# Windowed attention in blocks of two steps: both steps' scores ahead of their values and transposes

### Which function is being tuned?

```python
xn = layernorm(x)                                    # (4, 2048, 512)
# attention: RMS norm, 16 heads of 32, windows of 128 with the window before
q, k, v = split(rmsnorm(xn) * g @ Wqkv, 3)
scores = einsum('bhnqd,bhnkd->bhnqk', q, k_ext) * scale   # k_ext, v_ext: window before + own window, 256 keys
mask = (j > i) & (j <= i + 128)                      # the first window of a sequence: own keys alone
p = softmax(where(mask, scores, min))
attn = xn + (einsum('bhnqk,bhnkd->bhnqd', p, v_ext)) @ Wo
# experts: two of 128 for each token, capacity 128, weights (128, 512, 512)
y = g1 * (buf @ we)[idx1] + g2 * (buf @ we)[idx2]
out = x + attn + y
```

### Which lines change?

Two steps make a block. TensorE issues the scores of steps s+2 and s+3 together, into two halves of the score buffer (each head has 512 columns, of which each step takes 256), and waits for free score space only at the first; then values of s-2, transposes of s, values of s-1, transposes of s+1, and then the two to four units of the block in a row. SCHEDULE has four entries in place of eight: the output product of the pair's previous tile now stands between keys' and queries' units, and the last two queries' units stand ahead of the values' unit. GpSimd scales the second step, masks both, and scales the next block's first step at the end. ScalarE's exponentials of the first step are cut in two with one unit's read between; VectorE combines expert rows ahead of the two merges, and reads its units partly in the next block. No arithmetic is added or left out.

```diff
@@ -212,7 +212,7 @@
         banks += [ctx.enter_context(nc.psum_tensor(f"bank{k}", [P, 512], F32)) for k in range(4, 8)]
 
         t_ps, logit_ps, pos_ps, table_ps, count_ps, y_ps = banks[0:2], banks[2:4], banks[4:6], banks[6], banks[7], banks[2:4]
-        prev_ps, cur_ps = score_ps[:, :, 0:P], score_ps[:, :, P:2 * P]
+        prev_ps, cur_ps = ([score_ps[:, :, c:c + P] for c in (k * P, (k + 2) * P)] for k in range(2))
         pT_ps, o_ps, unit_ps = banks[4], banks[5], banks[6:8]
 
 
@@ -510,40 +510,42 @@
             gather(1, 0, 0)
 
             def gather_body(i):
-                for j in range(TB):
-                    n, a = i * TB + j, j % 2
-                    for grp in range(4):
-                        mask_probs(n * 4 + grp, grp)
-                        if not (is_last(i, NB) and j == TB - 1 and grp == 3):
-                            scale_probs(n * 4 + grp + 1, grp + 1)
-                        if not (is_last(i, NB) and j == TB - 1):
-                            if grp in (0, 1):
-                                gather(grp, n + 1, 1 - a)
-                            if grp == (3 if a else 2):
-                                change_values(n + 1, (j + 1) % TB)
-                        if j == 1 and grp == 2 and not is_last(i, NB):
+                for h in range(2):
+                    pair = i * 2 + h
+                    for k in range(4):
+                        step, a = pair * 8 + 2 * k, k // 2
+                        n, end = pair * 2 + a, is_last(i, NB) and h == 1
+                        scale_probs(step + 1, 1)
+                        mask_probs(step, 0)
+                        mask_probs(step + 1, 1)
+                        if not (end and a == 1):
+                            gather(k % 2, n + 1, 1 - a)
+                        if k == 1:
+                            change_values(pair * 2 + 1, 2 * h + 1)
+                        if k == 3 and not end:
+                            change_values(pair * 2 + 2, (2 * h + 2) % 4)
+                        if k == 2 and h == 0 and not is_last(i, NB):
                             carry_keys(i)
+                        if not (end and k == 3):
+                            scale_probs(step + 2, 0)
 
             repeated(pool, NB, gather_body)
 
 
 
         SCHEDULE = [
-            [("kq", 0, 0), ("kq", 0, 1)],
-            [("wo", 1, 0)],
-            [("kq", 0, 2), ("kq", 0, 3)],
-            [("kq", 1, 0), ("kq", 1, 1)],
-            [("kq", 1, 2), ("kq", 1, 3)],
-            [("wo", 0, 0)],
-            [("v", 0, 0)],
-            [("v", 1, 0)],
+            [("kq", 0, 0), ("kq", 0, 1), ("kq", 0, 2), ("kq", 0, 3)],
+            [("kq", 1, 0), ("wo", 1, 0), ("kq", 1, 1)],
+            [("kq", 1, 2), ("kq", 1, 3), ("v", 0, 0)],
+            [("wo", 0, 0), ("v", 1, 0)],
         ]
 
         UNITS = [u for step in SCHEDULE for u in step]
 
-        PROJECTION = [u for u in UNITS if u[0] in ("kq", "v")]
+        PROJECTION = [u for u in UNITS if u[0] == "kq"] + [u for u in UNITS if u[0] == "v"]
         FIRST_V = 8
         assert len(UNITS) == 12 and PROJECTION[FIRST_V] == ("v", 0, 0)
+        assert UNITS[10:] == [("wo", 0, 0), ("v", 1, 0)]
 
         def unit_exists(unit, i, h):
 
@@ -731,20 +733,21 @@
                     if h == 0:
                         wait(pe, carried, i)
 
-                wait(pe, score_read, step)
+                if s % 2 == 0:
+                    wait(pe, score_read, step)
                 keys = slice((2 * h + a) * P, (2 * h + a + 2) * P)
                 for hh in range(4):
                     rows_h = slice(32 * hh, 32 * hh + 32)
-                    ins = mm(score_ps[:, hh, 0:2 * P], q_sb[rows_h, h, grp, a * P:(a + 1) * P], k_sb[rows_h, grp, keys],
+                    ins = mm(score_ps[:, hh, (s % 2) * 2 * P:(s % 2 + 1) * 2 * P], q_sb[rows_h, h, grp, a * P:(a + 1) * P], k_sb[rows_h, grp, keys],
                              start=True, stop=True, tile_position=(32 * hh, 0))
                 ins.then_inc(score_done, 1)
 
             def values(i, h, s):
 
-                if s == -1:
+                if s < 0:
                     if is_first(i) and h == 0:
                         return
-                    i, h, s = (i, 0, 7) if h == 1 else (i - 1, 1, 7)
+                    i, h, s = (i, 0, s + 8) if h == 1 else (i - 1, 1, s + 8)
                 step, a, grp = (i * 2 + h) * 8 + s, s // 4, s % 4
                 n = (i * 2 + h) * 2 + a
                 slot = 2 * h + a
@@ -788,7 +791,6 @@
                     pe.wait_ge(init3, 2)
                     pe.wait_ge(y_copied, E)
                     scores(0, 0, 0)
-                elif u == FIRST_V + 1:
                     scores(0, 0, 1)
                 run_units([(u, unit)], -1, 1, -1)
 
@@ -798,16 +800,20 @@
                         held[u % 2] = unit_consumed(UNITS[u], i * 2 - 1)
                 for h in range(2):
                     pair, u = i * 2 + h, 0
-                    for s in range(8):
-                        units = list(enumerate(SCHEDULE[s], u))
-                        if not (is_last(i, NB) and h == 1 and s >= 6):
+                    for k in range(4):
+                        s = 2 * k
+                        if not (is_last(i, NB) and h == 1 and k == 3):
                             scores(i, h, s + 2)
+                            scores(i, h, s + 3)
+                        values(i, h, s - 2)
+                        probs_transposed(i, h, s)
                         values(i, h, s - 1)
-                        probs_transposed(i, h, s)
-                        run_units(units, pair, h, i)
-                        u += len(SCHEDULE[s])
+                        probs_transposed(i, h, s + 1)
+                        run_units(list(enumerate(SCHEDULE[k], u)), pair, h, i)
+                        u += len(SCHEDULE[k])
 
             repeated(pe, NB, body)
+            values(NB - 1, 1, 6)
             values(NB - 1, 1, 7)
             unit = ("wo", 1, 0)
             wait(pe, *held[0])
@@ -975,18 +981,20 @@
             def v_slot(pair, a):
                 return 2 * (1 - h_now[0]) + a
 
-            def exps(i, h, s):
+            def exps(i, h, s, heads):
                 if s >= 8:
                     i, h, s = (i, 1, s - 8) if h == 0 else (i + 1, 0, s - 8)
                 step = (i * 2 + h) * 8 + s
                 wait(act, nmx_made, step + 1)
 
-                wait(act, pT_done, step - 1)
-                for hh in range(4):
+                if heads[0] == 0:
+                    wait(act, pT_done, step - 1)
+                for hh in heads:
                     ins = sc.activation(probs[:, s % 2, hh * P:(hh + 1) * P], merged[:, s % 2, hh * P:(hh + 1) * P], ACT.Exp,
                                         bias=nmx[:, s % 2, hh:hh + 1],
                                         accum_out=psum_row[:, s % 2, hh:hh + 1])
-                ins.then_inc(probs_made, 1)
+                if heads[-1] == 3:
+                    ins.then_inc(probs_made, 1)
 
             routed(act)
             for a in range(2):
@@ -995,35 +1003,44 @@
             h_now[0] = 1
             for u, unit in enumerate(PROJECTION):
                 if u in (FIRST_V, FIRST_V + 1):
-                    exps(0, 0, u - FIRST_V)
+                    exps(0, 0, u - FIRST_V, range(4))
                 read_unit(unit, u, -1)
             for a in range(2):
                 round_xT(a, 1, 0)
             residual(0, 0, 0)
 
+            ACT_READS = [(0, 2), (0,), (0, 2), (1,)]
+
             def body(i):
                 for h in range(2):
                     h_now[0] = h
                     pair, u = i * 2 + h, 0
-                    for s in range(8):
-                        if s == 0 and not (is_first(i) and h == 0):
+                    for k in range(4):
+                        s = 2 * k
+                        units = [(unit, u + c) for c, unit in enumerate(SCHEDULE[k]) if c in ACT_READS[k] and unit_exists(unit, i, h)]
+                        u += len(SCHEDULE[k])
+                        copy_pT(i, h, s)
+                        if k in (1, 3) and not is_last(i, NB):
+                            round_xT(k // 2, pair + 2, i + 1)
+                        if k == 1:
+                            residual(pair * 2 + 1, 2 * h + 1, i)
+                        if k == 3 and not (is_last(i, NB) and h == 1):
+                            residual(pair * 2 + 2, (2 * h + 2) % 4, i + h)
+                        copy_pT(i, h, s + 1)
+                        if k == 0 and not (is_first(i) and h == 0):
                             read_o(pair * 2 - 1)
-                        if s == 4:
+                        if k == 2:
                             read_o(pair * 2)
-                        copy_pT(i, h, s)
-                        units = list(enumerate(SCHEDULE[s], u))
-                        u += len(SCHEDULE[s])
-                        if s in (1, 5) and not is_last(i, NB):
-                            round_xT(s // 4, pair + 2, i + 1)
```

(92 more changed lines are left out.)

### What does the profiler show before the change?

How to read it: one execution, slowest core, us unless ns; L and a number is a source line. 1 busy time by engine, 2 the same in 40 slices (tenths; PEclk the granted TensorE clock), 3 DMA queues, 4 the chain that set the end, 5 groups by cost and what they waited for, 6 DMA issues and landing times.

```text
span 1925.0 us, 45098 instructions
## 1 busy us (share of the span) xinstructions
PE 1842.1 (96%) x14372; PEld 1315.6 (68%) x14372; DVE 1242.0 (65%) x2452; ACT 999.0 (52%) x3199; POOL 1057.3 (55%) x1178
## 2 busy tenths in 40 slices
PE   6777999999999998999999999999999999999996
PEld 5665555554555556777787777778778777777874
DVE  7997232223111117878878878878878778787774
ACT  6986231111111116666666666666666666666664
POOL 2223322222322307777777776776777777776775
PEclk9999999999999999999999999999999999999998
DMA  8994899999999941212212121221211222121120
GB/s 314 349 396 174 335 404 402 407 401 388 402 408 400 401 195 61 73 62 88 66 59 91 61 66 65 82 71 56 91 60 65 78 69 71 60 87 62 63 67 28
DMA packets 113563, 340.59 MB, mean 177 GB/s; under 512 B 14064, under 2 KB 14064, under 8 KB 97136
## 3 DMA queue, kind: packets, MB, share of 16 engines
q1 hardware_dynamic: 74608, 239.37, 32.9%
q0 software_dynamic: 20480, 67.13, 10.3%
q10 hardware_dynamic: 18432, 33.56, 4.5%
HBM read 256.12 MB, written 83.89 MB: 177 GB/s over the span
## 4 chain that ended last, share of the span: by engine, by line
PE 37%; POOL 28%; issue 26%; DVE 6%; ACT 1%; POOLq 1%; DVEq 0%; DMA 0%; ACTq 0%
PE score_ps L677 23%; POOL probs L477 15%; PE bank L698 6%; POOL rows L503 6%; POOL v_change L488 3%; PE score_ps L668 3%; POOL pT_prev L482 3%; PE bank L770 1%; PE score_ps L738 1%; DVE bn L1039 1%; PE bank L760 1%; POOLq L39 1%; POOL slot_now L501 1%; DVE idx L1087 1%; DVE top L1082 1%
## 5 line engine op out<-in xcount | busy, mean ns | idle before, releaser
L986 ACT ACTIVATE probs<-merged,nmx 128x128 f32<-128x128 f32 x1024 | 399.2, 391 | 166.2 <-DVE nmx L1320 164.4
L677 PE MATMUL score_ps<-wexp,xT 128*128 128x512 f32 x1024 | 464.6, 597 | 5.6 <-DVE xT L1219 5.6
L482 POOL TENSOR_TENSOR pT_prev<-pT_all,keep_prev 128x512 f32<-128x512 f32 x256 | 299.2, 1169 | 224.1 <-ACT pT_all L965 219.9
L477 POOL TENSOR_TENSOR probs<-probs,rsum 128x512 f32<-128x512 f32 x256 | 340.7, 1331 | 44.6 <-DVE rsum L1329 44.6
L1219 DVE COPY xT<-score_ps 128x512 f32<-128x512 f32 x128 | 88.3, 691 | 378.9 <-PE score_ps L668 378.7
L677 PEld LDWEIGHTS score_ps<-wexp,xT 128*128 128x128 f32 x1024 | 187.6, 193 | 192.3 <-issue 188.1
L698 PE MATMUL bank<-xT_hi,wqkv_hi 128*128 128x256 f32 x1024 | 301.7, 295 | 3.5 <-DVE xT_lo L1298 2.9
L905 ACT ACTIVATE ysb<-score_ps 128x512 f32<-128x512 f32 x128 | 76.3, 596 | 421.3 <-PE score_ps L677 421.3
L698 PE MATMUL bank<-xT_lo,wqkv_hi 128*128 128x256 f32 x1024 | 291.3, 284 | 0.0
L698 PE MATMUL bank<-xT_hi,wqkv_lo 128*128 128x256 f32 x1024 | 290.5, 284 | 0.0
L965 ACT ACTIVATE pT_all<-bank 128x512 f32<-128x512 f32 x256 | 153.2, 598 | 234.3 <-PE bank L770 233.8
(11 more groups left out here) (158 smaller groups left out, 3159.5 us busy)
## 6 DMA issues: line engine op xcount, KB each, us to landing
wexp<-in_L_ffn_we SPq DMA_DIRECT2D x128, 1024.0 KB, 8.0
yb_rows<-ysb ACTq DMA_DIRECT2D x128, 256.0 KB, 7.8
x<-in_L_attn_x SPq DMA_DIRECT2D x64, 256.0 KB, 4.9
xT_tiles<-ysb SPq DMA_DIRECT2D x64, 256.0 KB, 4.9
xT<-xT_tiles SPq DMA_DIRECT2D x32, 512.0 KB, 4.4
acc<-in_L_attn_x SPq DMA_DIRECT2D x64, 256.0 KB, 4.6
out<-acc SPq DMA_DIRECT2D x64, 256.0 KB, 2.0
xa_rows<-rows SPq DMA_DIRECT2D x32, 256.0 KB, 5.9
```

What stands on the lines that cost most here:

```text
L477: gp.tensor_tensor(part, part, rsum[:, s % 2, :].unsqueeze(2).to_broadcast([P, 4, P]), ALU.mult).then_inc(probs_scaled, 1)
L482: gp.tensor_tensor(pT_prev[:, s % 2, :], pT_all[:, s % 2, :], keep_prev[:, :], ALU.mult).then_inc(pT_made, 1)
L677: ins = mm(y_ps[b % 2][:, :], rowsT[:, b % 2, k, :], wexp[:, b, k, :], start=(k == 0), stop=(k == KT - 1))
L986: ins = sc.activation(probs[:, s % 2, hh * P:(hh + 1) * P], merged[:, s % 2, hh * P:(hh + 1) * P], ACT.Exp, bias=nmx[:, s % 2, hh:hh + 1], ...
```

### How fast was the old version?

| what | value |
|---|---|
| median of 3 runs | 1929.61 us (1927.92 to 1929.9) |
| profiled execution | 1926.73 us, its span 1925.0 us |
| busy share of the span: PE, DVE, ACT, POOL | 96%, 65%, 52%, 55% |
| busy in the attention stage, in tenths (PE, DVE, ACT, POOL) | 9, 7 to 8, 6, 7 |
| granted TensorE clock | 9 in tenths (90% or more) in all slices but the last, 8 there |
| score matmul (L738), mean | 427 ns, x2048 |
| transpose (L770), mean | 287 ns |
| merge on DVE: copy, predicated copy, maximum | 690, 743, 686 ns |
| combine on DVE (L1341) | 1.30 us at 1407.82 |
| exponentials of a step on ACT (four, 1403.96 to 1405.61) | 1.65 us |

### What was predicted before the run?

The prediction took TensorE to bound the attention stage: net about 0.22 us saved in a block of 9.3, times 128 blocks, 28 us, less 5 us given back by other engines, for 1906 us, between 1884 and 1938.

### What happened to the run time?

The edit hardly moved the run time (+0.49%).

The changed kernel takes 1938.31 us (1937.99 to 1938.95, 5 runs) beside 1929.76 us (1927.92 to 1931.3, 5 runs) for the kernel before: a ratio of 1.0049, 95% interval 1.0037 to 1.006. The granted TensorE clock is 0.99 in both.

The account below looks back on a forecast made before the run.

Parts of the forecast that it names:

- switches between kinds of matmul: On TensorE inside a step: scores to values 0.33 us, values to transposes 0.20, units to scores 0.37; two switches halved in number.
- Scores of two steps together: TensorE's scores in a block: the second scores add about 0.45 us where one step takes 0.64, saving about 0.2.
- One switch fewer from units: TensorE, units to scores: one switch goes in each block, saving about 0.1 us more in the matmuls themselves.
- The new switch: TensorE, from transposes to values in each block: a new cost put at 0.05 to 0.1 us.
- The feared wait: Third unit waits 0.4 us per block for ScalarE's read, 51 us, giving 1953 us; chance of any slower result 0.21.
- The other engines give some back: GpSimd, VectorE and ScalarE loops nearly as long as the block, and the third unit's wait, give back 5 us.

### Why was the prediction wrong?

The forecast was 1906 us, 24 under the kernel before. Measured were 1938.3, which is 8.6 over the kernel before.

**The main cause.** The prediction added up switches between kinds of matmul and had no term for the time from one step's transposes to the next step's. That is the step that failed. TensorE's transposes of both steps use one PSUM bank. In the new order they would start 1.16 us apart by TensorE's own work (0.59 us from transposes to values, 0.57 from values to transposes), but through the bank it takes 1.44 us: transposes, ScalarE's 0.60 us copy out of the bank, transposes. So the second transposes come 0.28 us late in each of 128 blocks of two steps, 36 us by these starts; the profile itself puts down 0.21 us of it as a wait for the copy (22.6 us in 106 waits, in a stretch of a thousand us). Before, a whole step of 4.6 us lay between two transposes.

Three runs show it. With both values moved ahead, so that nothing stands between the two transposes, their distance stayed 1.43 us, and the kernel took 1993.3 us. With ScalarE's copy of the first step halved (half of its heads left out), the second transposes came 0.21 us earlier in a block. The kernel took 1903.0 us in place of 1927.7 when this was tried without VectorE's cap, the extra minimum that a quarter of the merges have. And with the first transposes ahead of both values, so that two steps' values fill the time, the wait was gone, and the kernel took 1911.8 us; this order also has one switch fewer. The wait on the copy stands in the program (the transposes wait for all earlier copies); the prediction never put its duration beside the new distance. The Trainium skill (PSUM — Partial Sum Buffer, "PSUM bank collisions raise a hardware error") says that two engines may not touch one bank in the same partitions at once, whatever the columns, so the transposes cannot start on a part of the bank already copied; no run here tries that.

**The savings were there, and larger than forecast.** Scores of two steps together save 0.21 us a block (10.31 to 8.61 us in a round of eight blocks), put at 0.2. One switch fewer from units (the twelve-matmul products that fill the rest of a block) to scores saves 0.18 (units 48.20 to 46.73 us in a round, in the run where the fourth unit does not wait), put at 0.1. Together 51 us.

**The new switch was undersized.** Transposes to values cost 0.59 us from start to start, transposes to units 0.41: 0.18 us a block, 23 us, where the prediction had 0.05 to 0.1. The gaps at switches in the profile before, 0.20 to 0.37 us between weight loads, were the nearest measure, and the prediction went under all of them. The Trainium skill (TensorEngine Tiling (Array Packing), "Key Properties") says that a change of tiling mode drains TensorE; in the rows transposes and units are 128x128 and values 128x32, so the 0.18 us more is in line with it. No run separates a drain from other costs of the switch.

**Right in kind, wrong in place: a unit that waits for its bank.** The prediction feared that the third unit would wait in every block for ScalarE's read, 51 us. In the changed kernel no such wait stands in the profile. The fourth unit does wait, for VectorE's read behind two capped merges: 0.57 us between matmuls that else are 0.12 apart, once in a round of 75 us. With that read moved into the second merge, the kernel took 1930.3 us and not 1938.3, so this wait makes 8 us, as much as the measured loss. It is not the reason why the forecast gain of 24 us is missing; the bank's wait and the switch, 59 us together, are that. The feared wait did come in other orders: 0.9 to 1.6 us in four of eight blocks when a unit was put between the two transposes, and 0.9 us in the capped block with the halved copy.

**The sum.** Saved are 0.40 us a block (1.70 and 1.47 us in a round of eight blocks). Lost are 0.42 (values and transposes 15.82 to 19.20 us in a round): the delay of 0.28 and the switch of 0.18, less 0.03 as the units follow the second transposes a little sooner. Over 128 blocks that is a loss of 3 us. The fourth unit's wait adds 8 us. That makes 11 us; the two profiled executions, 1926.7 and 1938.7 us, are 12.0 apart, the medians 8.6.

**"The other engines give some back", 5 us.** The size was near the truth (8 us), the loop was not seen in its right place: TensorE waits for VectorE in the capped block, and for GpSimd once in a thousand us (1.9 us). But the loops are close behind. With a unit between the two transposes the kernel took 2013.5 us: four of eight blocks fell to 8.7 us, and in the others TensorE waited 0.2 or 1.3 us for GpSimd's scaling and 0.9 us or more for ScalarE's read. And the halved copy alone gave 8.5 us of its 27, since the capped block grew by 0.77 us as VectorE came late.

What stays open: how much of the 0.59 us by which the capped block grew, in the order with the first transposes ahead (1911.8 us), comes from VectorE's stretched operations alone, since that order was not run without the cap. No run gives the transposes a second bank either.

### What carries over to other kernels?

When two copies of the same stage are moved together, write down for each buffer they share the time from first use to free (here 1.44 us), and compare it with the new distance between the two (here 1.16 us); a wait that never showed at a distance of 4.6 us becomes the bound. A block of several units with two banks needs the reader's place in the other engines' programs checked for each unit, at the block with the most other work, not at the mean one. A gain on the bounding engine is lost again wherever one block in a round has another bound: look at the blocks one by one before trusting a sum over 128.

### What did the runs show of the hardware?

VectorE operations with two SBUF operands stretch while GpSimd computes. The combine of expert rows took 2.07 us in the changed kernel while GpSimd ran two scalings back to back (1407.29 to 1409.32), 1.30 us in the kernel before beside a mask, and 0.74 us at the shortest in either. The subtraction that makes xT_lo took 3.39 us in place of 0.66 in the run with the halved copy, where gather, values' difference and scaling followed each other on GpSimd. Both ended 0.5 to 0.6 us after GpSimd's last operation of the row. A gather alone does no harm: the same subtraction took 0.66 us at 1405.26 in the changed kernel, inside a gather from 1405.00 to 1406.01.

The Trainium skill (SBUF — State Buffer, "SBUF: two separate sides") says that such VectorE operations and GpSimd share a pair of ports that the one that starts first holds for a whole instruction. The trace agrees that one engine stands still while the other works, and shows besides that VectorE did not get in between GpSimd's instructions that followed each other. It also goes the other way: GpSimd's scaling took 1.49 us, not 1.04 as most of them in the changed kernel, in a step of the kernel before where VectorE's subtraction began 0.09 us ahead of it (1403.84 and 1403.93). But the first to start did not always win: the subtraction of 3.39 us began at 1473.97 by the profile, GpSimd's values' difference at 1474.52, and that took its usual 1.30 us.

VectorE's operations on PSUM (copy, cap and predicated copy of the merges) took 0.68 to 0.77 us in every run.
